# Scores and value products of an attention and expert network on four 64x64 tiles of the TensorE array

### Which function is being tuned?

```python
q = (xn @ Wq).reshape(b, n, H, DH).transpose(0, 2, 1, 3) * scale
k, v = split(xn @ Wkv)                      # one head of 64, shared by all 16
k, v = concatenate([null_k, k]), concatenate([null_v, v])
sim = einsum('bhid,bjd->bhij', q, k) + concatenate([null_bias, attn_bias])
sim = where(causal_mask, neg, sim); sim = where(mask, sim, neg)
out = einsum('bhij,bjd->bhid', softmax(sim), v)
return layernorm(out.reshape(b, n, 1024) @ Wo, g_out)
```

### What was edited?

Keys and values are kept plain, once on each half of the partitions (`kT`, `vv`). Each score matmul takes 64 rows of one head and gives a 64x64 block; each value product takes 64 rows and 64 columns. The order of heads in the score bank differs between the two sequences (`slot`), and with it the loads of the biases. Value products of the two sequences go to two PSUM banks; the transposed probabilities have one bank, once two.

```diff
+def slot(b, r):
+
+    return r ^ b
 ...
-        pair_ones = sb("pair_ones", [P, 2])
+        pair_ones = sb("pair_ones", [P, SEQ, 2])
         kscale = sb("kscale", [P, 1])
 
         qT = sb("qT", [P, 2, NP, GW])
-        kBD = sb("kBD", [P, 2, TPG, SEQ, 2, S])
-        vBD = sb("vBD", [P, 2, TPG, SEQ, 2, DH])
+        kT = sb("kT", [P, 2, TPG, SEQ, S])
+        vv = sb("vv", [P, 2, TPG, SEQ, DH])
 ...
-            pr = attention("pr", [P, H, S])
+            pr = attention("pr", [P, NP, 2, S])
 ...
-        prT_ps = ps("prT_ps", [P, NP, P])
-        pair_ps = ps("pair_ps", [P, 2, BANK])
-        pv_ps = pair_ps[:, 0, :].rearrange("p (c i) -> p c i", c=NP)
+        prT_ps = ps("prT_ps", [P, NP // 2, P])
+        pv_ps = ps("pv_ps", [P, SEQ, NP, S])
+        pair_ps = ps("pair_ps", [P, BANK])
         proj_ps = ps("proj_ps", [P, BANK])
-        proj_banks = [proj_ps[:, :], pair_ps[:, 1, :]]
+        proj_banks = [proj_ps[:, :], pair_ps[:, :]]
         y_ps = ps("y_ps", [P, BANK])
+        pv_banks = [pv_ps[:, b].rearrange("p c i -> p (c i)") for b in range(SEQ)]
         gate_ps = [scores_ps[:, n * 8:n * 8 + 8, :].rearrange("p h j -> p (h j)") for n in range(2)]
-        up_ps = [prT_ps[:, n * 4:n * 4 + 4, :].rearrange("p c n -> p (c n)") for n in range(2)]
+        up_ps = [prT_ps[:, :, :].rearrange("p c n -> p (c n)"), pv_banks[1]]
 ...
-        REST_LOADS = {"L0": 7 * 16, "L1": 5 * 16, "L3": 7 * 16}
+        REST_LOADS = {"L0": 12 * 16, "L1": 8 * 16, "L3": 12 * 16}
 ...
-                sp.dma_start(w["bnull"], rows(a[s["bnull"]], P, 0, 0, [[1, H]])).then_inc(n, 16)
-                if name != "L1":
-                    for half in range(SEQ):
-                        sp.dma_start(w["bias"][half * S:half * S + S], a["fside_16xSxS_0"].rearrange("h i j -> i h j")
-                                     ).then_inc(n, 16)
+                for b in range(SEQ):
+                    for r in range(2):
+                        part, heads = slice(b * S, b * S + S), slice(slot(b, r) * HALF, slot(b, r) * HALF + HALF)
+                        sp.dma_start(w["bnull"][part, heads], rows(a[s["bnull"]], S, r, 0, [[2, HALF], [1, 1]]),
+                                     allow_slow_non_contiguous=True).then_inc(n, 16)
+                        if name != "L1":
+                            sp.dma_start(w["bias"][part, heads],
+                                         a["fside_16xSxS_0"].rearrange("(n r) i j -> r i n j", r=2)[r]).then_inc(n, 16)
 ...
-            for half in range(SEQ):
-                sp.dma_start(rel_rows[half * S:half * S + S],
-                             bass.AP(rel_dram.tensor, 0, [[1, S], [NPOS, H], [1, S]])).then_inc(rel_landed, 16)
+            for b in range(SEQ):
+                for r in range(2):
+                    sp.dma_start(rel_rows[b * S:b * S + S, slot(b, r) * HALF:slot(b, r) * HALF + HALF],
+                                 bass.AP(rel_dram.tensor, r * NPOS, [[1, S], [2 * NPOS, HALF], [1, S]])).then_inc(rel_landed, 16)
 ...
-                    last = nc.tensor.matmul(qss_ps[half][:, at:at + 2], sq[:, n % 2, t * P:(t + 1) * P], pair_ones[:, :],
-                                            start=True, stop=True)
+                    for b in range(SEQ):
+                        last = nc.tensor.matmul(qss_ps[half][b * S:(b + 1) * S, at:at + 2],
+                                                sq[:, n % 2, t * P + b * S:t * P + (b + 1) * S], pair_ones[:, b, :],
+                                                start=True, stop=True)
                 last.then_inc(sq_used, 1)
 
-            def scores(u, t, half):
+            def scores(u, t):
 
                 tile, par = u * TPG + t, u % 2
-                if t == 0 and half == 0:
+                if t == 0:
 
                     pe.wait_ge(proj_free[bank_of(u, "q", NP - 1)], nth_in_bank(u, "q", NP - 1) + 1)
                 if tile:
-                    pe.wait_ge(scores_used, 2 * (tile - 1) + half + 1)
-                for n in range(half * NP // 2, (half + 1) * NP // 2):
-                    for b in range(SEQ):
-                        last = nc.tensor.matmul(
-                            scores_ps[b * S:(b + 1) * S, 2 * n:2 * n + 2, :].rearrange("p h j -> p (h j)"),
-                            qT[:, par, n, t * P + b * S:t * P + (b + 1) * S],
-                            kBD[:, par, t, b].rearrange("p h j -> p (h j)"), start=True, stop=True)
+                    pe.wait_ge(scores_used, 2 * tile)
+                for n in range(NP):
+                    for s in range(2):
+                        for b in range(SEQ):
+                            rows_of = slice(slot(b, s) * DH, slot(b, s) * DH + DH)
+                            last = nc.tensor.matmul(
+                                scores_ps[b * S:(b + 1) * S, s * NP + n, :],
+                                qT[rows_of, par, n, t * P + b * S:t * P + (b + 1) * S],
+                                kT[rows_of, par, t, b, :], start=True, stop=True)
                 last.then_inc(scores_done, 1)
 
             def probs_transposed(tile, half):
-                pe.wait_ge(pr_ready, 2 * tile + half + 1)
-                if tile:
-                    pe.wait_ge(prT_ready, 2 * (tile - 1) + half + 1)
-                for n in range(half * NP // 2, (half + 1) * NP // 2):
-                    last = nc.tensor.transpose(prT_ps[:, n, :], pr[:, 2 * n:2 * n + 2, :].rearrange("p h j -> p (h j)"),
+                if half == 0:
+                    pe.wait_ge(pr_ready, 2 * tile + 2)
+                if tile or half:
+                    pe.wait_ge(prT_ready, 2 * tile + half)
+                for n in range(NP // 2):
+                    last = nc.tensor.transpose(prT_ps[:, n, :], pr[:, half * NP // 2 + n].rearrange("p s j -> p (s j)"),
                                                ident[:, :])
                 last.then_inc(prT_done, 1)
 
-            def values(tile, b):
+            def values(tile):
 
                 u, t = divmod(tile, TPG)
-                if b == 0:
-                    if t == 0:
-                        pe.wait_ge(v_ready, u + 1)
-                    pe.wait_ge(prT_ready, 2 * tile + 2)
-                if tile or b:
-                    pe.wait_ge(oT_ready, 2 * tile + b)
-                if b == 0 and tile + 1 in (2 * TPG, 3 * TPG):
+                if t == 0:
+                    pe.wait_ge(v_ready, u + 1)
+                pe.wait_ge(prT_ready, 2 * tile + 2)
+                if tile:
+                    pe.wait_ge(oT_ready, 2 * tile)
+                if tile + 1 in (2 * TPG, 3 * TPG):
                     pe.wait_ge(qss_read, 2 * ((tile + 1) // TPG - NG + 1))
-                nc.tensor.matmul(pv_ps, vBD[:, u % 2, t, b].rearrange("p h d -> p (h d)"), prT[:, :, b * S:(b + 1) * S],
-                                 start=True, stop=True).then_inc(pv_done, 1)
+                for b in range(SEQ):
+                    for s in range(2):
+                        r = slot(b, s)
+                        last = nc.tensor.matmul(pv_ps[r * DH:(r + 1) * DH, b], vv[s * S:(s + 1) * S, u % 2, t, b, :],
+                                                prT[s * S:(s + 1) * S, :, b * S:(b + 1) * S], start=True, stop=True)
+                    last.then_inc(pv_done, 1)
 ...
-                    values(tile - 2, 0)
-                scores(u, t, 0)
+                    values(tile - 2)
+                scores(u, t)
                 if first:
                     for n in range(NP - 2, NP):
                         query_sums(u, n)
-                if values_due:
-                    values(tile - 2, 1)
-                scores(u, t, 1)
 ...
                 if behind >= 1:
-                    for half in range(2):
-                        probs_transposed(tile - 1, half)
+                    probs_transposed(tile - 1, 0)
                 place(3)
                 if behind >= 2:
                     out_projection(tile - 2, 0)
                 place(4)
+                if behind >= 1:
+                    probs_transposed(tile - 1, 1)
 ...
-            values(LAST_TILE - 1, 0)
-            probs_transposed(LAST_TILE, 0)
-            values(LAST_TILE - 1, 1)
-            probs_transposed(LAST_TILE, 1)
-            for quarter in range(2):
-                out_projection(LAST_TILE - 1, quarter, 4)
-            values(LAST_TILE, 0)
-            out_projection(LAST_TILE - 1, 2, 4)
-            values(LAST_TILE, 1)
-            out_projection(LAST_TILE - 1, 3, 4)
+            values(LAST_TILE - 1)
+            for half in range(2):
+                probs_transposed(LAST_TILE, half)
+                out_projection(LAST_TILE - 1, half)
+            values(LAST_TILE)
             for half in range(2):
                 out_projection(LAST_TILE, half)
 ...
-                        src = kvT[0:DH, :].rearrange("p (t b j) -> p t b j", t=TPG, b=SEQ)
-                        for h in range(2):
-                            nc.scalar.activation(kBD[h * DH:(h + 1) * DH, par, :, :, h, :], src, ACT.Copy)
```

(75 more changed lines are left out.)

### What does the profiler show before the change?

The page is one execution under the profiler, slowest core; times in us unless marked ns, Lnnn a source line. Parts: engine busy times, 40 slices in busy tenths (PEclk is TensorE's granted clock), DMA queues, the critical chain, the costliest instruction groups (busy, mean ns, idle before and its releaser), DMA issues.

```text
span 513.6 us, 7435 instructions; the slowest of 8 cores (495.8 to 513.6 us)
## 1 busy us (share of the span) xinstructions
PE 459.4 (89%) x2574; PEld 351.9 (69%) x2574; DVE 389.6 (76%) x955; ACT 221.0 (43%) x432; POOL 200.7 (39%) x205
## 2 busy tenths in 40 slices
PE   4896988995899986989997999999999999999874
PEld 4774766663588654878765767888778877676553
DVE  4764889999766899855699978677776736689985
ACT  1673454542653433744444331432243466554431
POOL 8018655565503625600555600030000106877630
PEclk9798989999897988855787888888999999999998
DMA  7442000500000019000000001900000000000011
GB/s 151 109 133 80 25 1 1 134 2 1 0 1 1 1 37 270 0 2 0 1 1 1 1 1 9 218 0 2 0 1 0 2 1 1 1 1 1 1 41 43
DMA packets 26869, 16.41 MB, mean 32 GB/s; under 512 B 12984, under 2 KB 26064, under 8 KB 26832
## 3 DMA queue, kind: packets, MB, share of 16 engines
q1 hardware_dynamic: 26832, 15.93, 12.4%
HBM read 14.87 MB, written 1.06 MB: 31 GB/s over the span
## 4 chain that ended last, share of the span: by engine, by line
PE 51%; DVE 31%; SPq 5%; ACT 4%; issue 4%; POOL 2%; DMA 2%; POOLq 0%; DVEq 0%; ACTq 0%
PE y_ps L711 7%; PE scores_ps L836 6%; PE prT_ps L836 6%; PE pair_ps L639 5%; PE proj_ps L639 5%; PE pair_ps L693 4%; PE scores_ps L667 4%; DVE den L1694 4%; PE pair_ps L865 3%; DVE rs_a L1433 3%; PE y_ps L865 3%; DVE mx L1681 3%; DVE X L1594 3%; PE prT_ps L678 2%; DVE rs_b L1435 2%
## 5 line engine op out<-in xcount | busy, mean ns | idle before, releaser
L1332 POOL TENSOR_TENSOR sc<-sc,mx 128x512 f32<-128x512 f32 x48 | 51.0, 1064 | 118.9 <-DVE mx L1684 118.2
L1326 POOL TENSOR_TENSOR bm<-bias_late,mk 128x512 f32<-128x512 f32 x32 | 42.6, 1334 | 67.5 <-issue 67.5
L693 PE MATMUL pair_ps<-prT,vBD 128*128 128x512 f32 x96 | 56.1, 668 | 14.4 <-ACT oT L1055 7.5
L1340 POOL TENSOR_TENSOR pr<-sc,rc 128x512 f32<-128x512 f32 x48 | 51.6, 1076 | 39.4 <-issue 24.2
L667 PEld LDWEIGHTS scores_ps<-kBD,qT 128*64 128x64 f32 x768 | 45.0, 146 | 29.9 <-issue 27.6
L711 PE MATMUL y_ps<-wo_late,oT 128*128 128x256 f32 x240 | 61.7, 413 | 0.0
L667 PE MATMUL scores_ps<-kBD,qT 128*64 128x128 f32 x768 | 56.5, 295 | 0.0
L711 PEld LDWEIGHTS y_ps<-wo_late,oT 128*128 128x128 f32 x240 | 49.0, 210 | 8.8 <-issue 1.2
L1694 DVE TENSOR_REDUCE den<-sc 128x8 f32<-128x512 f32 x48 | 32.5, 678 | 17.2 <-ACT sc L1070 16.7
L1070 ACT ACTIVATE sc<-sc 128x512 f32<-128x512 f32 x48 | 30.1, 627 | 24.1 <-POOL sc L1332 24.0
L1075 ACT ACTIVATE prT<-prT_ps 128x512 f32<-128x512 f32 x48 | 27.9, 589 | 22.9 <-PE prT_ps L678 22.9
(11 more groups left out here) (321 smaller groups left out, 1052.5 us busy)
## 6 DMA issues: line engine op xcount, KB each, us to landing
wq_landing<-in_L_cond_Wq SPq DMA_DIRECT2D x3, 1024.0 KB, 7.3
X<-in_x SPq DMA_DIRECT2D x4, 256.0 KB, 4.4
wo_early<-in_L_cond_Wo SPq DMA_DIRECT2D x1, 1024.0 KB, 7.7
wo_late<-in_L_cond_Wout SPq DMA_DIRECT2D x1, 1024.0 KB, 9.0
wo_early<-in_L_cond_w_down SPq DMA_DIRECT2D x1, 1024.0 KB, 6.4
wq_landing<-in_L_cond_w_gate SPq DMA_DIRECT2D x2, 512.0 KB, 8.2
qT<-in_L_cond_w_up SPq DMA_DIRECT2D x2, 512.0 KB, 8.4
wo_late<-in_L_cond_Wo SPq DMA_DIRECT2D x1, 1024.0 KB, 7.0
```

Source lines behind the costliest of these rows:

```text
L693: nc.tensor.matmul(pv_ps, vBD[:, u % 2, t, b].rearrange("p h d -> p (h d)"), prT[:, :, b * S:(b + 1) * S], start=True, stop=True).then_inc ...
L1326: nc.gpsimd.tensor_tensor(bm[:, heads, :], bias[:, heads, :], mk[:, :].unsqueeze(1).to_broadcast([P, HALF, S]), ALU.add).then_inc(bm_ready, 1)
L1332: nc.gpsimd.tensor_tensor(sc[:, heads, :], sc[:, heads, :], mx[:, heads].unsqueeze(2).to_broadcast([P, HALF, S]), ALU.subtract).then_inc(s ...
L1340: nc.gpsimd.tensor_tensor(pr[:, heads, :], sc[:, heads, :], rc[:, heads].unsqueeze(2).to_broadcast([P, HALF, S]), ALU.mult).then_inc(pr_re ...
```

### How long did it take before?

| | before |
|---|---|
| time, three executions | 505.96, 504.69, 518.75 us |
| span of the profiled execution, slowest core | 513.6 us (cores 495.8 to 513.6) |
| TensorE busy, weight loads busy | 459.4 us (89%), 351.9 us (69%) |
| VectorE busy | 389.6 us (76%) |
| ScalarE, GpSimd busy | 221.0 us (43%), 200.7 us (39%) |
| chain that ended last, by engine | PE 51%, DVE 31%, SP queue 5%, ACT 4% |
| 60 to 120 us: PE, DVE busy | 52.36, 55.31 us of 60 |
| 440 to 514 us: PE, DVE busy | 61.76, 57.97 us of 74 |

### What was expected?

TensorE and VectorE together were taken to bound the attention stages. Scores +53, value products and waits -31 and start +5 gave +27 us of work, about +10 us on the end after VectorE's cover: 514 us, 8 in 10 between 488 and 537.

### What happened to the run time?

The edit cost 3.1% of the run time.

The change makes the kernel slower: 521.39 us median of 4 executions (518.44 to 522.09), 1.0306 times before, 95% interval 1.0263 to 1.035. Ratios compare executions in which no die ran at a lower clock than the other.

What follows compares the result with a forecast made beforehand.

Steps and rivals of the forecast that it cites:

- largest term: Score matmuls on TensorE: doubled records and weight loads add 2.2 us per tile, 53 us of work over 24 tiles.
- the start: Loads before the attention stages: four null bias loads of 4-byte elements and four bias loads, estimated at plus 5 us.
- Value products: TensorE value products: four smaller matmuls per tile overlap in two banks, saving about 1.1 us on each of 24 tiles, 26 us.
- 5 us of waits: TensorE idle before value products: part of 14.4 us, mostly for the copy out of the single bank, saved, say 5 us.
- Scores: TensorE score matmuls: 64-column weight loads, about 68 ns each one after another, make 4.4 us per tile against 2.2, plus 53 us.
- strongest rival: Scores: four tiles load and stream side by side, scores stay 2.2 us, time 490 us; faster by over 2% given 0.30.
- VectorE covers part: Attention stages: VectorE covers part of the +27 us of work, leaving about +10 us on the end.
- the sum 53 - 31 + 5: Whole kernel: scores +53, value products and their waits -31, start +5, giving +27 us of work.
- first and last terms: Of the sum: first, scores, plus 53 us of work; last, the loads at the start, plus 5 us.

### Why the time came out slower, and which step of the prediction missed

The main cause of the slowdown is the load of the null bias, not TensorE. Split into four loads of 4-byte pieces per layer, it holds up the load queue at the start: the output weights land at 51.1 us in place of 36.4, GpSimd's bias waits for them, and the first maximum comes at 56.0 us in place of 40.2. Loading that one small tensor plainly, with all the rest of the change kept, gave 0.9998 of the time before (0.9962 to 1.0033); splitting it alone in the kernel before cost 1.0382 (1.0328 to 1.0437).

The prediction named 514 us and slower as the likeliest side. The direction came true and the time fell into its range, but largely by luck: its largest term had the wrong sign, and the start, which cost three times what it said, made up for that. Step by step:

- *Value products: about 26 us less work, if the four matmuls of a tile overlap.* It held: 56.1 us busy became 30.6. With a single bank, two tiles at a time, it was 57.4 us, so all of it comes from having both sequences in flight at once. The prediction also counted on 5 us of waits, and took the 14.4 us of idle time before the value products as mostly the copy out of the single bank. That copy was 7.5 us of it, and this wait went; the other 7.0 us were for the transposed probabilities, and that wait grew to 22.1 us.
- *Scores: 53 us more work, because weight loads of 64 columns go one after another at 68 ns.* This is the step that failed. Scores fell from 56.5 to 31.2 us, and 64 loads and matmuls took 1.11 us, 17 ns each. Nor is 68 ns the price of a 64-column load: the query sums, which stream only 2 columns, took 43 to 49 ns per record with loads of 64 columns. The rows of before could not tell a load that is serial over the whole array from one that is serial within its tile: 128-column loads use every column, and the old scores already alternated between two column tiles. With the score matmuls reordered so that only two tiles take turns, the same 1536 records took 50.4 us; with four, 31.0 us. The Trainium skill, TensorEngine Tiling (Array Packing), Key Properties, says that different tiles can run weight loads and matmuls in parallel; these runs agree. The prediction's strongest rival was just this, four tiles truly side by side, with scores unchanged and a time of 490 us. Its condition came true, and more; its time did not: even with the null bias loaded plainly the kernel took 505.6 us.
- *Start: plus 5 us, for four null bias loads of 4-byte elements and four bias loads.* Right place, size off by three: plus 15.8 us. All of it is the null bias: with that loaded plainly and the bias loads still four, the first maximum came at 40.5 us. The price was read from the issue of one old load (1.22 us). But where the split was made alone, the 4-byte loads themselves were issued in 0.6 to 0.9 us; what they cost is the issue of the loads behind them, up to 7.94 us each there and up to 4.49 us in the change. The packets of the whole run rose from 26,869 to 32,877, and 6,000 of the 6,008 more are under 512 bytes. The Trainium skill, DMA: Bandwidth & Descriptors, Why small descriptors are slow (HBM only), names a fixed cost per packet and per descriptor; the traces agree in so far as the bytes hardly changed (16.41 and 16.53 MB) and the count rose. Whether that cost is what held up the issue they do not show: from 25 to 40 us the DMA engines were busy only 0.16 to 0.17 of the time on average.
- *VectorE covers part.* It covers more than thought, and covers a gain, not a loss. In the 85 us from the first maximum on, VectorE was busy 75.7 us before and 74.9 us after, while TensorE fell from 69.8 to 62.6 us; the stage took 84.9 us in both. With half of the score matmuls and value columns of the kernel before left out and every old handover kept, 42 us less work, the kernel fell by about 10 us and this stage by 1.3.

So the sum 53 - 31 + 5 missed by its first and last terms in opposite ways: TensorE's two groups lost 51 us rather than gaining 27 (53 less 26), nearly all of it without effect on the time, and the start cost 16 rather than 5. Some 4 us came back in later stages, half in the experts and half in L3.

What stays open: 42 us less work with the old handovers was worth about 10 us, the 51 us of the change with the plain null load were worth nothing on the slowest core and 2 us on the median one. By stage the two kernels are alike in L3 (67.6 and 67.9 us, before 70.3). The change with the plain null load gains 2 us more in the expert stage; against the run with less work it lacks 2.6 us at the end of the kernel, 2.5 in tiles 8 to 12, 1.8 on the step to tile 8, and 1.2 to 1.3 each at the start and over L0. Two things in the traces could take this. Handing over whole tiles, and both halves of the probabilities at once, is one; it was not tried alone. The clock is another: over L0 the granted clock was 0.96 before and 0.86 after, and the same 128 records of the early output projection took 37.1 us in place of 30.3. But the run with less work had this too (0.83, and 36.8 us), so the clock does not set the two apart. Putting the PSUM banks and the order of the steps back as they were made no stage clearly shorter, in a run with too much disturbance for an interval.

### What carries over to other kernels?

Price a new layout by its smallest load as well as by its matmuls: 16 values, spread over 128 partitions in 2,048 pieces of 4 bytes, delayed a whole kernel by 16 us, and it is found on the queue's chain behind it, not at its own line. Before counting on saved TensorE work, read which engine is near full in that stage: with VectorE busy 76 of 85 us over L0, TensorE's 7 us less there moved nothing. Load the rows whole and reorder them on the chip: four operations of 0.24 us did it here.

### What did the runs show of the hardware?

- Four 64x64 tiles run side by side: 64 float32 score records with their loads took 1.11 us, and 1.86 us in an order that uses two tiles in turn (31.0 and 50.4 us over the kernel).
- Two tiles that use different rows and write different partitions of one PSUM bank overlap fully: the value products in one bank took 57.4 us for 192 records of 64 rows and columns, the full-array ones 56.1 us for 96. Four of the small records took 1.08 us, two of the large ones 1.12.
- Loads of 64 columns in two column tiles are also side by side: the query sums, which stream only 2 columns, took 6.3 and 5.5 us in their two groups for 128 records each, and 10.1 and 8.9 us for 64 of 128 columns each. That is 46 ns in place of 148 per record.
- Less TensorE work came with a lower granted clock over the kernel: 0.944 before, 0.911 for the change with the plain null load (medians of all cores and undisturbed executions on one chip), and 0.936 where the other order of the scores gave 19.4 us of work back. The Trainium skill, TensorE: Matmul & The Clock Gate, What's actually happening, has an idle level of 1.2 GHz and a busy one of 2.4 GHz. The granted clock in these traces is a share of full speed: the kernel after shows 0.50 from 25 to 30 us and 1.00 from 35 to 40 us, and the figure of a whole kernel is a mean over its span.
